# Projections with one plain float32 matmul for each product, and a third buffer for their weights

## The chip, the cores and the metric

One Trainium2 chip, all 8 cores, one launch. The metric is the time in microseconds (us) of the slowest core. Each core computes half of the tokens of one of the four sequences (256 rows of output), and does the work ahead of them over 512 rows, padded with zeros for the first half.

## The reference

Three layers one after the other, each on a layer-normed input and added to the stream: a quantised feed-forward layer (half weight), gated delta-rule attention, and the same feed-forward layer again. The change is in the attention's projections:

```python
x = x + 0.5 * ffn(layernorm(x), lut, gate_idx, up_idx, down_idx)
# attention, on x = layernorm(x): 4 x 512 tokens, HID = 512, H = 16 heads of 128
q = silu(conv(x @ Wq.T));  k = silu(conv(x @ Wk.T)) * SCALE;  v = silu(conv(x @ Wv.T))   # causal, 4 taps
a = sigmoid(x @ Wa.T + ba); beta = sigmoid(x @ Wb.T + bb);    g = sigmoid(x @ Wg.T)
o = delta_scan(q, k, v, a, beta)          # 512 sequential steps
x = x + (layernorm(o) * ln_w + ln_b) * g @ Wo.T
x = x + 0.5 * ffn(layernorm(x), ...)
```

All inputs and the output are float32.

## The kernel before

A core runs four stages, each a block of its own: `quantised_ffn` (L116), `projections` (L404), `scan` (L635) and `out_ffn`. A stage starts when all engines have ended the one ahead of it.

In `projections` every token of the core (512) is worked on. UNITS (L443) is the list of 80 units: 16 heads by the five matrices k, v, q, a, g (MATS, L399). A unit is one 128-column slice of one weight matrix against the transposed normalised input: KH = 4 products over the 512 input features, added up in one of six PSUM banks `pp`. k, v and a have 512 columns, q has 260 and g 256 (`cols`, L446).

The stage begins with DVE's statistics of the rows (`row_stats`), POOL's reciprocal root (L499), DVE's normalisation `xn` (L102, a helper that the first stage calls too), PE's transposes (L514), which wait for `xn_done`, and ACT's copies out of PSUM. Each transposed slice is copied twice: into `xh` as float32r, and into `xnT` as float32 (L557, L558). DVE subtracts them into `xl` (L603). PE then makes the small product for beta (L519), and waits for all of `xh` and `xl`.

The weights W[h] of a head (5 matrices, 1280 KB) lie in `w[h % 2]`, two buffers that are shared with the first stage: SP loads heads 0 and 1 there, behind the first store (L225 to L227), and ahead of the index load of the next round of its loop (L220). Later heads are loaded by ACT's queue (`load_w`, L541), issued in unit v of head h for head h+2. For every unit ACT copies the weights into `wh` as float32r (`split_w`, L546), one head ahead, and POOL subtracts them into `wl` (L505). PE does three passes for each product, low by high, high by low and high by high:

```python
passes = [(p[h % 2][:, i, k, :], q[:, k, lo:hi]) for k in range(KH) for p, q in ((wl, xh), (wh, xl), (wh, xh))]
```

For a unit of k, v or q, ACT opens the causal convolution (L578), DVE adds three taps (L628), ACT takes the sigmoid (L566) and DVE multiplies (L613). Units of a and g end with a sigmoid by ACT (L587, L590). SP stores the results of four heads at a time (L488), and the scan's loads (L821) come behind the last stores.

In `out_ffn`, L1508 multiplies the attention's output by Wo: 2 x 16 plain float32 products with 512 columns. L1527 makes gate and up of the last feed-forward layer: plain float32 products with 256 columns, 4 for each of 22 groups. In the first stage L306, L351, L342 and L363 make the weights from the table and the indices (`idx`, loaded by SP at L212).

Of the kernel before, what the change touches and what calls it, by code (L numbers as in the profile page):

```python
# [5 lines left out]
F32 = mybir.dt.float32  # L6
F32R = mybir.dt.float32r
# [4 lines left out]
ALU = mybir.AluOpType  # L12
ACT = mybir.ActivationFunctionType

CORES = 8
P = 128
# [38 lines left out]
def after(eng, sem, n):  # L55

    if n > 0:
        eng.wait_ge(sem, n)
# [57 lines left out]
def quantised_ffn(nc, xt, ident, x, lut, idx_d, gu_d, wd_d, W, w, w_in):  # L116


    with ExitStack() as ctx:
# [86 lines left out]
        @block.sync  # L206
        def _(sp):
            def load_idx(p):

                after(sp, bit_done, p - 1)  # L210
                after(sp, upper_done, 2 * (p - 1))
                sp.dma_start(idx[p % 2][:, 0:width(p)], idx_d[:, start(p):start(p) + width(p)]).then_inc(idx_in[p % 2], 16)  # L212

            sp.dma_start(lut_sb[:, :], lut.rearrange("(o k) -> o k", o=1).broadcast_to([P, LUT])).then_inc(lut_in, 16)
            load_idx(0)
            sp.dma_start(xt[:, :, :], x.rearrange("(t p) h -> p t h", p=P)).then_inc(x_in, 16)
            load_idx(1)
            for p in range(1, PIECES + 1):
                if p + 1 < PIECES:
                    load_idx(p + 1)  # L220
                q = p - 1
                sp.wait_ge(look, STEP * (q + 1))
                dst = gu_d[:, start(q):start(q) + width(q)] if q < OT else wd_d[:, start(q) - GU:start(q) - GU + width(q)]
                sp.dma_start(dst, lev[q % 2][:, 0, 0:width(q)]).then_inc(stored[q % 2], 16)
                if p == 1:  # L225
                    for h in range(2):
                        sp.dma_start(w[h][:, :, :, :], W[h]).then_inc(w_in[h], 16)  # L227
            for j in range(2):
                sp.wait_ge(stored[j], 16 * len(range(j, PIECES, 2)))
# [168 lines left out]

MATS = "kvqag"  # L399

BACK = K // 2 * 2


def projections(nc, xt, ident, w, w_in, x1, live, k_d, v_d, a_d, q_d, g_d, b_d, W, cw_d, ba, Wb, bb):  # L404
# [3 lines left out]
    with ExitStack() as ctx:  # L408
# [2 lines left out]
        M = len(MATS)  # L411
        xn = s_.sb("xn", [P, TT, HID])
        xnT = s_.sb("xnT", [P, KH, T])
        xh, xl = (s_.sb(n, [P, KH, T], F32R) for n in ("xh", "xl"))
        wh, wl = ([s_.sb(f"{n}{j}", [P, M, KH, P], F32R) for j in range(2)] for n in ("wh", "wl"))
        cw = s_.sb("cw", [P, H, 3, K + 1])
        bac = s_.sb("bac", [P, H])
        wb = s_.sb("wb", [P, KH, H])
# [16 lines left out]
        out = s_.sems("out", 2)  # L435
        b_out, x_out = s_.sem("b_out"), s_.sem("x_out")
        consts_done, stats, rstd_done, xn_done = (s_.sem(n) for n in ("consts_done", "stats", "rstd_done", "xn_done"))
        tp_done, tp_free, xh_done, xl_done = (s_.sem(n) for n in ("tp_done", "tp_free", "xh_done", "xl_done"))
        wh_done, wl_done = s_.sem("wh_done"), s_.sem("wl_done")
        b_mm, b_sig, b_done = s_.sem("b_mm"), s_.sem("b_sig"), s_.sem("b_done")  # L440
        proj_done, conv_open, taps, conv_done = (s_.sem(n) for n in ("proj_done", "conv_open", "taps", "conv_done"))
        gate_done, silu_done, sig_done = (s_.sem(n) for n in ("gate_done", "silu_done", "sig_done"))
# [51 lines left out]
        @block.gpsimd  # L494
        def _(pool):
            pool.memset(half[:, :], -0.5).then_inc(consts_done, 1)
            pool.wait_ge(consts_done, 1)
            pool.wait_ge(stats, 2 * TT + 1)
            pool.tensor_tensor(rstd[:, :], ve[:, :], half[:, :], ALU.pow).then_inc(rstd_done, 1)  # L499
            for n, (h, m) in enumerate(UNITS):  # L500

                i = MATS.index(m)
                pool.wait_ge(wh_done, n + 1)
                after(pool, proj_done, n - 2 * M + 1)
                pool.tensor_tensor(wl[h % 2][:, i, :, :], w[h % 2][:, i, :, :], wh[h % 2][:, i, :, :].bitcast(F32), ALU.subtract)\  # L505
                    .then_inc(wl_done, 1)

        @block.tensor
        def _(pe):
            pe.wait_ge(xn_done, TT)  # L510
            for k in range(KH):
                after(pe, tp_free, k - 1)
                for t in range(TT):
                    last = pe.transpose(tp[k % 2][:, t * P:(t + 1) * P], xn[:, t, k * P:(k + 1) * P], ident[:, :])  # L514
                last.then_inc(tp_done, 1)
            pe.wait_ge(tp_free, KH)
            pe.wait_ge(par_in, 16 * 5)
            for k in range(KH):
                last = pe.matmul(tp[0][0:H, :], wb[:, k, :], xnT[:, k, :], start=(k == 0), stop=(k == KH - 1))  # L519
            last.then_inc(b_mm, 1)  # L520
            pe.wait_ge(xh_done, KH)
            pe.wait_ge(xl_done, KH)
            for n, (h, m) in enumerate(UNITS):
                pe.wait_ge(wh_done, n + 1)
                pe.wait_ge(wl_done, n + 1)
                if n >= RP:

                    if UNITS[n - RP][1] in "kvq":
                        pe.wait_ge(conv_done, conv_no(n - RP) + 1)
                    else:  # L530
                        pe.wait_ge(sig_done, sig_no(n - RP) + 1)
                lo, hi = cols(m)
                i = MATS.index(m)
                passes = [(p[h % 2][:, i, k, :], q[:, k, lo:hi]) for k in range(KH) for p, q in ((wl, xh), (wh, xl), (wh, xh))]
                for j, (p, q) in enumerate(passes):
                    last = pe.matmul(pp[n % RP][:, 0:hi - lo], p, q, start=(j == 0), stop=(j == len(passes) - 1))  # L536
                last.then_inc(proj_done, 1)

        @block.scalar
        def _(act):  # L540
            def load_w(h):  # L541

                after(act, wl_done, M * (h - 1))
                act.dma_start(w[h % 2][:, :, :, :], W[h]).then_inc(w_in[h % 2], 16)

            def split_w(n):  # L546

                h, i = UNITS[n][0], n % M
                act.wait_ge(w_in[h % 2], 16 * (h // 2 + 1))
                after(act, proj_done, n - 2 * M + 1)  # L550
                act.activation(wh[h % 2][:, i, :, :], w[h % 2][:, i, :, :], ACT.Copy).then_inc(wh_done, 1)  # L551

            for n in range(M):
                split_w(n)
            for k in range(KH):
                act.wait_ge(tp_done, k + 1)
                act.activation(xh[:, k, :], tp[k % 2][:, :], ACT.Copy).then_inc(xh_done, 1)  # L557
                act.activation(xnT[:, k, :], tp[k % 2][:, :], ACT.Copy).then_inc(tp_free, 1)  # L558
            act.wait_ge(b_mm, 1)
            act.wait_ge(par_in, 16 * 5)  # L560
# [7 lines left out]
            for n, (h, m) in enumerate(UNITS):  # L568
                if m == MATS[0] and h % HC == 0 and h >= 2 * HC:

                    act.wait_ge(out[h // HC % 2], 16 * M * (h // HC // 2))
                act.wait_ge(proj_done, n + 1)
                lo, hi = cols(m)
                p = pp[n % RP][:, 0:hi - lo]
                if m in "kvq":
                    i = MATS.index(m)
                    after(act, silu_done, conv_no(n) - RY + 1)
                    act.activation(y[conv_no(n) % RY][:, 0:hi - lo], p, ACT.Identity,  # L578
                                   bias=cw[:, h, i, K:K + 1], scale=cw[:, h, i, K - 1:K]).then_inc(conv_open, 1)
                    if m in "vq":  # L580
                        gate(n - 1)
                    if m == "v" and h + 2 < H:
                        load_w(h + 2)
                else:
                    if m == "a":
                        gate(n - 1)
                        act.activation(res_of(h, m), p.rearrange("p (c t) -> p c t", t=SUP), ACT.Sigmoid,  # L587
                                       bias=bac[:, h:h + 1]).then_inc(sig_done, 1)
                    else:
                        act.activation(res_of(h, m), p.rearrange("p (c t) -> p c t", t=SUP), ACT.Sigmoid).then_inc(sig_done, 1)  # L590
                if h < H - 1:
                    split_w(n + M)

        @block.vector
        def _(dve):
            row_stats(dve, xt, TT, st, mv, ve, stats)
            dve.wait_ge(rstd_done, 1)
            row_norm(dve, xt, TT, mv, rstd, xn, xn_done)
            for k in range(KH):

                dve.wait_ge(tp_free, k + 1)
                dve.wait_ge(xh_done, k + 1)
                dve.tensor_tensor(xl[:, k, :], xnT[:, k, :], xh[:, k, :].bitcast(F32), ALU.subtract).then_inc(xl_done, 1)  # L603

            dve.wait_ge(b_sig, 1)
            dve.wait_ge(par_in, 16 * 5)
            dve.tensor_tensor(be[:, 0, :], be[:, 1, :], liv[:, :], ALU.mult).then_inc(b_done, 1)
# [1008 lines left out]
def program(nc, t):  # L1616
# [7 lines left out]
    with ExitStack() as ctx:  # L1624

        s_ = Space(nc, ctx, "ab")
        xt, ident = s_.sb("xt", [P, TT, HID]), s_.sb("ident", [P, P])
        w, w_in = [s_.sb(f"w{j}", [P, len(MATS), KH, P]) for j in range(2)], s_.sems("w_in", 2)
        quantised_ffn(nc, xt, ident, t["x"], t["lut"], t["idx"], gu_d, wd_d, t["W"], w, w_in)
        projections(nc, xt, ident, w, w_in, x1, t["live"], k_d, v_d, a_d, q_d, g_d, b_d, t["W"], t["conv"], t["ba"], t["Wb"], t["bb"])  # L1630

# [38 lines left out]
```

## Time and profile before

| | us |
|---|---|
| median of 3 runs | 1654.86 |
| lowest and highest | 1639.04 and 1689.0 |
| span of the profiled execution, slowest core (5) | 1639.5 |
| span of its fastest core (0) | 1609.6 |
| first projection pass to the end of the last, core 5 | 272.5 to 449.8 |

Of the span PE is busy for 77%, DVE for 73%, ACT for 41%, POOL for 35%. PE busy means that a matmul was in the array or on its way through it, so its share alone does not show how dense the stream is; the distance between starts does. PEclk, the granted clock, is a share of 2.4 GHz, and 0.50 is the lower level. An entry such as L536 is a line of the kernel; "x8" counts instructions. A plain float32 product stands in the trace as two matmul records, one of float32r as one.

### The profile page before, as it was taken

The numbers are of one execution on the slowest core, as the hardware profiler recorded it, in microseconds if no ns is written. First come the engines' busy times: TensorE is split into PE (matmuls) and PEld (weight loads), VectorE is DVE, ScalarE is ACT, GpSimd is POOL, SyncE is SP. The second block draws the span as 40 slices with busy tenths as digits, with TensorE's granted clock in tenths as the row PEclk, the third lists the DMA queues.
The fourth block names the chain that finished last, engine by engine and source line by source line (L and its number), as shares of the span: only waits on it lengthen the run. The fifth ranks groups of instructions, "written<-read, shape, count | busy, mean of one in ns | idle before, by whom it ended". The sixth has DMA issues, their size and how long they took to land. (4 is left out here: it accounts for less than half of the span.)

```text
span 1639.5 us, 17111 instructions; the slowest of 8 cores (1609.6 to 1639.5 us)
## 1 busy us (share of the span) xinstructions
PE 1262.0 (77%) x4592; PEld 727.7 (44%) x4592; DVE 1203.9 (73%) x3109; ACT 670.6 (41%) x1730; POOL 568.9 (35%) x667
## 2 busy tenths in 40 slices
PE   3777666999936888798897787877768768664999
PEld 1222224888802444454453444534434334231665
DVE  7999885766727774847846768789999899897310
ACT  8998973666504232233232332332423423220210
POOL 0000003555433431413413424266475573543100
PEclk8777777999956676768666888777887878765999
DMA  4222211578660110010110110101101011000900
GB/s 142 89 77 74 74 51 52 163 216 212 147 155 27 57 34 26 33 59 27 45 46 26 39 65 27 39 26 39 63 28 39 27 57 47 26 1 8 367 0 13
DMA packets 57182, 112.51 MB, mean 69 GB/s; under 512 B 4608, under 2 KB 37744, under 8 KB 52608
## 3 DMA queue, kind: packets, MB, share of 16 engines
q1 hardware_dynamic: 55072, 93.07, 18.2%
q10 hardware_dynamic: 2016, 18.35, 3.8%
q8 instruction: 38, 0.62, 0.2%
q14 instruction: 56, 0.46, 0.1%
HBM read 84.88 MB, written 26.53 MB: 68 GB/s over the span
## 5 line engine op out<-in xcount | busy, mean ns | idle before, releaser
L1240 DVE TENSOR_TENSOR sc_tmp<-sc_G,sc_r 128x56 f32<-128x56 f32 (+6 forms) x896 | 286.3, 331 | 14.2
L1247 DVE TENSOR_TENSOR sc_r<-sc_r,sc_tmp 128x56 f32<-128x56 f32 (+6 forms) x896 | 258.3, 301 | 13.3 <-issue 0.2
L923 POOL TENSOR_TENSOR sc_S<-sc_S,sc_Ab 128x1024 f32<-128x1024 f32 x28 | 66.4, 2373 | 361.4 <-PE sc_pZ L1010 284.9
L1060 PE MATMUL sc_pW<-sc_busy 128*128 128x512 bf16 x479 | 169.6, 499 | 21.9 <-DVE sc_S L1312 21.9
L1226 DVE TENSOR_TENSOR sc_z<-sc_zt,sc_pC 128x128 f32<-128x128 f32 (+5 forms) x126 | 50.4, 400 | 172.3 <-PE sc_pC L1024 169.6
L1137 ACT ACTIVATE sc_X<-sc_pX,sc_mask 64x16 f32<-64x16 f32 (+4 forms) x768 | 137.9, 274 | 41.3 <-PE sc_pX L984 39.9
L306 ACT ACTIVATE f_lev<-f_m,f_half_of,f_less 128x1024 uint16<-128x1024 int32 (+2 forms) x102 | 137.4, 1456 | 14.4 <-PE f_pgu L257 7.5
L257 PE MATMUL f_pgu<-f_xnT,f_lev 128*128 128x512 f32 (+1 forms) x176 | 106.2, 771 | 45.1 <-DVE f_lev L363 45.1
L505 POOL TENSOR_TENSOR pr_wl<-ab_w,pr_wh 128x512 fp32r<-128x512 f32 x80 | 103.2, 1301 | 85.0 <-ACT pr_wh L551 80.7
L628 DVE SCALAR_TENSOR_TENSOR pr_y<-pr_pp,pr_cw,pr_y 128x511 f32<-128x511 f32 (+1 forms) x144 | 95.0, 660 | 50.6 <-ACT pr_y L578 47.2
L876 POOL TENSOR_TENSOR sc_Dp<-sc_Dp,sc_a 128x64 f32<-128x64 f32 (+7 forms) x128 | 106.1, 829 | 45.2 <-DVE sc_WF L1259 28.3
L1024 PE MATMUL sc_pC<-sc_X,sc_wS 64*128 64x128 f32 (+4 forms) x192 | 73.5, 472 | 62.7 <-ACT sc_wS L1179 62.7
L1020 PE MATMUL sc_pC<-sc_ident,sc_W 128*64 128x128 f32 x96 | 33.1, 345 | 102.6 <-DVE sc_W L1257 102.6
L536 PE MATMUL pr_pp<-pr_xh,pr_wl 128*128 128x512 f32 (+2 forms) x320 | 111.2, 348 | 0.0
L536 PE MATMUL pr_pp<-pr_xl,pr_wh 128*128 128x512 f32 (+2 forms) x320 | 111.0, 347 | 0.0
L536 PE MATMUL pr_pp<-pr_xh,pr_wh 128*128 128x512 f32 (+2 forms) x320 | 110.9, 347 | 0.0
L954 PE MATMUL sc_pG<-sc_kk,sc_ones 128*128 128x448 f32 x128 | 91.0, 803 | 8.0 <-DVE sc_kk L800 4.2
L1053 PE MATMUL sc_pZ<-sc_wF,sc_kS 32*128 32x128 f32 x448 | 94.9, 340 | 0.0
L1060 PEld LDWEIGHTS sc_pW<-sc_busy 128*128 128x128 bf16 x479 | 54.9, 121 | 89.3 <-issue 65.9
L1158 ACT ACTIVATE sc_S<-sc_pZ 128x256 f32<-128x256 f32 x112 | 42.9, 383 | 123.2 <-PE sc_pZ L1053 123.2
L1179 ACT ACTIVATE sc_wS<-sc_pC 64x128 f32<-64x128 f32 x96 | 25.9, 269 | 164.8 <-PE sc_pC L1020 164.7
L1051 PE MATMUL sc_pZ<-sc_S,sc_ident 128*128 128x256 f32 x224 | 93.2, 505 | 0.0
(173 smaller groups left out, 2484.0 us busy)
## 6 DMA issues: line engine op xcount, KB each, us to landing
ab_w<-in_W ACTq DMA_DIRECT2D x14, 1280.0 KB, 7.5
sc_Ab<-al_d SPq DMA_DIRECT2D x15, 1024.0 KB, 4.7
sc_b<-b_d SPq DMA_DIRECT2D x16, 512.0 KB, 5.5
f_idx<-in_idx SPq DMA_DIRECT2D x15, 512.0 KB, 4.5
ou_gu<-gu_d SPq DMA_DIRECT2D x1, 5504.0 KB, 36.8
gu_d<-f_lev SPq DMA_DIRECT2D x10, 512.0 KB, 3.6
k_d<-pr_k SPq DMA_DIRECT2D x4, 1024.0 KB, 7.1
v_d<-pr_v SPq DMA_DIRECT2D x4, 1024.0 KB, 10.3
```

The costliest lines, as they stand in the source:

```text
L257: last = pe.matmul(bank[0:m, :], weight(o, mat, k), xnT[:, k, :], start=(k == 0), stop=(k == KH - 1))
L306: act.activation(words[:, h::2], m0[u][:, 0:w], ACT.Identity, bias=half_of[:, j, 0, h:h + 1], scale=less[:, j, h:h + 1]).then_inc(cand_don ...
L505: pool.tensor_tensor(wl[h % 2][:, i, :, :], w[h % 2][:, i, :, :], wh[h % 2][:, i, :, :].bitcast(F32), ALU.subtract)\
L536: last = pe.matmul(pp[n % RP][:, 0:hi - lo], p, q, start=(j == 0), stop=(j == len(passes) - 1))
L628: ins = dve.scalar_tensor_tensor(yt[:, j:wdt], p[:, 0:wdt - j], cw[:, h, i, K - 1 - j:K - j], yt[:, j:wdt], ALU.mult, ALU.add)
L876: pool.tensor_tensor(Dp[u][:, :, :, s - 1, s:], Dp[u][:, :, :, s, s:], av.broadcast_to([P, NB, N, BLK + 1 - s]), ALU.mult).then_inc(dp_ste ...
L1051: pe.matmul(u_bank(i), ident[:, :], S[g][:, i::TILE, :], start=True, stop=False)
L1053: last = pe.matmul(u_bank(i)[:, t * D:(t + 1) * D], kS[c % 2][at, g * TG + t, :], wF[g][at, t, :], start=False, stop=(t == TG - 1))
L1060: pe.matmul(pW[:, :], busy[:, 0:P], busy[:, :], start=True, stop=True)
L1137: ins = act.activation(dst[..., n, :], src[..., n, :], ACT.Copy, scale=mask_[:, n:n + 1])
L1240: dve.tensor_tensor(tmp[g][:, :, 0:m], f, r[u][:, HEADS[g], j * BLK + s:j * BLK + s + 1].broadcast_to([P, HG, m]), ALU.mult).then_inc(chai ...
L1247: dve.tensor_tensor(rb, rb, tmp[g][:, :, 0:m], ALU.add).then_inc(chain[g], 1)
```

## The change

Each product becomes one plain float32 matmul of `w` and `xnT`. The high and low halves of weights and input (`xh`, `xl`, `wh`, `wl`), the instructions that make them on ACT, POOL and DVE, and their semaphores go. `w` gets a third buffer (RW = 3). SP loads three heads in the first stage. PE waits for the weights themselves, once a head, and ACT issues the load for head h+2 in unit k of head h, with a wait for the products of head h-1.

```diff
@@ quantised_ffn, sync
                 if p == 1:
-                    for h in range(2):
+                    for h in range(RW):
                         sp.dma_start(w[h][:, :, :, :], W[h]).then_inc(w_in[h], 16)
@@ projections
+RW = 3
...
-        xh, xl = (s_.sb(n, [P, KH, T], F32R) for n in ("xh", "xl"))
-        wh, wl = ([s_.sb(f"{n}{j}", [P, M, KH, P], F32R) for j in range(2)] for n in ("wh", "wl"))
@@ gpsimd
-            for n, (h, m) in enumerate(UNITS):
-
-                i = MATS.index(m)
-                pool.wait_ge(wh_done, n + 1)
-                after(pool, proj_done, n - 2 * M + 1)
-                pool.tensor_tensor(wl[h % 2][:, i, :, :], w[h % 2][:, i, :, :], wh[h % 2][:, i, :, :].bitcast(F32), ALU.subtract)\
-                    .then_inc(wl_done, 1)
@@ tensor
-            pe.wait_ge(xh_done, KH)
-            pe.wait_ge(xl_done, KH)
             for n, (h, m) in enumerate(UNITS):
-                pe.wait_ge(wh_done, n + 1)
-                pe.wait_ge(wl_done, n + 1)
+                if m == MATS[0]:
+                    pe.wait_ge(w_in[h % RW], 16 * (h // RW + 1))
...
-                passes = [(p[h % 2][:, i, k, :], q[:, k, lo:hi]) for k in range(KH) for p, q in ((wl, xh), (wh, xl), (wh, xh))]
-                for j, (p, q) in enumerate(passes):
-                    last = pe.matmul(pp[n % RP][:, 0:hi - lo], p, q, start=(j == 0), stop=(j == len(passes) - 1))
+                for k in range(KH):
+                    last = pe.matmul(pp[n % RP][:, 0:hi - lo], w[h % RW][:, i, k, :], xnT[:, k, lo:hi], start=(k == 0), stop=(k == KH - 1))
                 last.then_inc(proj_done, 1)
@@ scalar
             def load_w(h):
 
-                after(act, wl_done, M * (h - 1))
-                act.dma_start(w[h % 2][:, :, :, :], W[h]).then_inc(w_in[h % 2], 16)
-
-            def split_w(n):
-
-                h, i = UNITS[n][0], n % M
-                act.wait_ge(w_in[h % 2], 16 * (h // 2 + 1))
-                after(act, proj_done, n - 2 * M + 1)
-                act.activation(wh[h % 2][:, i, :, :], w[h % 2][:, i, :, :], ACT.Copy).then_inc(wh_done, 1)
-
-            for n in range(M):
-                split_w(n)
+                after(act, proj_done, M * (h - RW + 1))
+                act.dma_start(w[h % RW][:, :, :, :], W[h]).then_inc(w_in[h % RW], 16)
+
             for k in range(KH):
                 act.wait_ge(tp_done, k + 1)
-                act.activation(xh[:, k, :], tp[k % 2][:, :], ACT.Copy).then_inc(xh_done, 1)
                 act.activation(xnT[:, k, :], tp[k % 2][:, :], ACT.Copy).then_inc(tp_free, 1)
...
-                    if m == "v" and h + 2 < H:
-                        load_w(h + 2)
+                    if m == "k" and 0 < h <= H - RW:
+                        load_w(h + RW - 1)
...
-                if h < H - 1:
-                    split_w(n + M)
@@ vector
-            for k in range(KH):
-
-                dve.wait_ge(tp_free, k + 1)
-                dve.wait_ge(xh_done, k + 1)
-                dve.tensor_tensor(xl[:, k, :], xnT[:, k, :], xh[:, k, :].bitcast(F32), ALU.subtract).then_inc(xl_done, 1)
-
@@ program
-        w, w_in = [s_.sb(f"w{j}", [P, len(MATS), KH, P]) for j in range(2)], s_.sems("w_in", 2)
+        w, w_in = [s_.sb(f"w{j}", [P, len(MATS), KH, P]) for j in range(RW)], s_.sems("w_in", RW)
```

## Rows read from the trace of the kernel before

**Rows 1.** Stretches: length, busy of PE, PEld, DVE, ACT, POOL; PEclk, DMA share, GB/s.

```profile
420.00:440.00 20.00, 20.00 (x112) 17.46 (x111) 15.59 (x24) 12.24 (x24) 10.81 (x9) 1.00 0.65 172
272.50:450.00 177.50, 177.34 (x961) 153.97 (x960) 126.07 (x194) 109.83 (x203) 96.31 (x75) 1.00 0.68 180
```

**Rows 2.** Timeline, PE, projections: start us, length us, engine, line, operation.

```profile
355.55 0.28 PE L536 MATMUL pr_pp<-pr_xh,pr_wl 128*128 128x260 f32 x1
...
358.35 0.39 PE L536 MATMUL pr_pp<-pr_xh,pr_wl 128*128 128x512 f32 x1
358.58 0.39 PE L536 MATMUL pr_pp<-pr_xl,pr_wh 128*128 128x512 f32 x1
...
366.61 0.28 PE L536 MATMUL pr_pp<-pr_xh,pr_wl 128*128 128x260 f32 x1
```

**Rows 3.** Groups by line, 272.5 to 450: busy us, mean ns, idle before, releaser.

```profile
L505 POOL TENSOR_TENSOR pr_wl<-ab_w,pr_wh 128x512 fp32r<-128x512 f32 x75 | 96.3, 1294 | 85.0 <-ACT pr_wh L551 80.7 <-PE pr_pp L536 4.3
```

**Rows 4.** Timeline, PE, plain float32 products of the last stage.

```profile
1545.41 27.63 PE L1508 MATMUL ou_po<-ou_wo,ou_og 128*128 128x512 f32 x64
...
1581.83 1.89 PE L1527 MATMUL ou_pm<-ou_xnT,ou_gu 128*128 128x256 f32 x8
1583.56 1.89 PE L1527 MATMUL ou_pv<-ou_xnT,ou_gu 128*128 128x256 f32 x8
```

**Rows 5.** Stretches, inside the products of L1527.

```profile
1580.00:1600.00 20.00, 20.00 (x95) 17.60 (x94) 2.53 (x6) 2.30 (x6) 0.00 (x0) 1.00 0.00 0
```

**Rows 6.** Tile `w`: landing of its loads.

```profile
DMA to landing us min/median/max: 5.6/7.5/11.2
```

**Rows 7.** Timeline, all engines, head of the projections.

```profile
254.78 6.87 POOL L505 TENSOR_TENSOR pr_wl<-ab_w,pr_wh 128x512 fp32r<-128x512 f32 x5
254.85 5.68 DVE L102 TENSOR_SCALAR pr_xn<-ab_xt,pr_mv,pr_rstd 128x512 f32<-128x512 f32 x4 [1.21 <-POOL pr_rstd L499]
...
260.58 1.97 PE L514 MATMUL pr_tp<-ab_ident,pr_xn 128*128 128x128 f32 x8 [11.08 <-DVE pr_xn L102]
...
266.14 6.43 PE L519 MATMUL pr_tp<-pr_xnT,pr_wb 128*16 128x512 f32 x8 [1.18 <-ACT pr_xnT L558]
272.51 0.50 PE L536 MATMUL pr_pp<-pr_xh,pr_wl 128*128 128x512 f32 x1
```

**Rows 8.** Line L102: durations ns min/median/max, first and last start.

```profile
L102 DVE TENSOR_SCALAR f_xn<-ab_xt,f_mv,f_rstd x4: 541/542/546, 14.5 to 15.9; 128x512 f32<-128x512 f32 x4
```

**Rows 9.** Stretches, head of the projections.

```profile
268.00:270.00 2.00, 2.00 (x4) 0.29 (x2) 0.00 (x0) 0.00 (x0) 0.00 (x0) 0.50 0.00 0
272.00:273.00 1.00, 1.00 (x4) 0.45 (x3) 0.00 (x0) 0.38 (x1) 0.00 (x0) 1.00 0.00 0
```

**Rows 10.** Timeline, SP's queue, from the projections' end to the scan's start.

```profile
448.04 0.51 SPq L488 DMA_DIRECT2D k_d<-pr_k  x1
...
465.69 0.35 SPq L821 DMA_DIRECT2D sc_k<-k_d  x1
```

**Rows 11.** Stretches, tail of the projections.

```profile
455.00:460.00 5.00, 0.00 (x0) 0.00 (x0) 0.00 (x0) 0.00 (x0) 0.00 (x0) 0.50 1.06 283
```

**Rows 12.** Timeline, SP's queue and DVE, second and third piece of the first stage.

```profile
32.11 0.43 SPq L212 DMA_DIRECT2D f_idx<-in_idx  x1
...
47.42 0.69 DVE L342 TENSOR_SCALAR f_m<-f_idx 128x1024 int32<-128x1024 int32 x1
49.05 7.31 DVE L363 COPY_PREDICATED f_lev<-f_bits,f_lev 128x4096 f32<-128x4096 uint8 x2 [0.94 <-ACT f_lev L306]
```

**Rows 13.** Tile `idx`: landing of its loads.

```profile
DMA to landing us min/median/max: 3.6/4.5/12.3
```

**Rows 14.** L536, the same row on cores 0 and 5; L1508, core 0, then 5.

```profile
L536 PE MATMUL pr_pp<-pr_xh,pr_wl x320: 277/389/499, 272.5 to 449.3; 128*128 128x512 f32 x96, 128*128 128x260 f32 x32, 128*128 128x256 f32 x32
...
L1508 PE MATMUL ou_po<-ou_wo,ou_og x64: 592/592/595, 1515.6 to 1542.6; 128*128 128x512 f32 x64
L1508 PE MATMUL ou_po<-ou_wo,ou_og x64: 592/592/595, 1545.4 to 1572.5; 128*128 128x512 f32 x64
```

More of the change, by code:

```diff
@@ L437, in projections @@
         consts_done, stats, rstd_done, xn_done = (s_.sem(n) for n in ("consts_done", "stats", "rstd_done", "xn_done"))
-        tp_done, tp_free, xh_done, xl_done = (s_.sem(n) for n in ("tp_done", "tp_free", "xh_done", "xl_done"))
-        wh_done, wl_done = s_.sem("wh_done"), s_.sem("wl_done")
+        tp_done, tp_free = s_.sem("tp_done"), s_.sem("tp_free")
         b_mm, b_sig, b_done = s_.sem("b_mm"), s_.sem("b_sig"), s_.sem("b_done")
```

## Prediction

> **What bounds the kernel now.** I read the page's time slices first, to find the stage that the diff touches (projections, about 250 to 465 us), then the busy time by stretches for it, then the timeline of each engine at its head and its tail. In the stretch from 272.5 to 450.0 us PE is busy for 177.3 of 177.5 us at a granted clock of 1.00, the upper of its two levels (2.4 GHz); in the sample of 20 us inside it, PE is busy for 20.00 [rows 1]. DVE has 126 us of work there, ACT 110, POOL 96: each has room. So this stage lasts as long as PE's stream of matmuls. The reader should see that the three passes for each product have no hole between them: a pass with 512 columns starts every 0.23 us, and the same pass of the next head comes 366.61 - 355.55 = 11.06 us later; 16 heads are 177.0 us [rows 2]. The work that makes the high and low halves runs on the engines with room: the 75 subtractions on POOL in this stretch cost 1.29 us each, and POOL waits 85 us for others [rows 3]. What the change takes from ACT and POOL inside the stage is thus off the path; what it does to PE is on it.
>
> **The price of a plain float32 product.** The trace has this operation elsewhere. L1508 does 2 x 16 plain products of 512 columns, each with its own weights, and the trace holds 64 records: two for a product. They fill 27.63 us, less the 0.59 us of the last one's own length, over 63 steps: 0.429 us a record, 0.858 us a product [rows 4]. For 256 columns L1527 starts its next group of 8 records, that is 4 products, after 1583.56 - 1581.83 = 1.73 us [rows 4], at a clock of 1.00 [rows 5]. Operands and shapes are those of the new line 534: 128x128 weights that change with each product, and a normalised, transposed input that moves.
>
> New head: k, v and a have 4 products of 512 columns each, 12 x 0.858 = 10.30 us; g has 4 of 256, 1.73 us; q has 4 of 260, 1.73 x 260/256 = 1.76 us. Sum 13.79 us, 16 heads 220.6 us. Against 177.0 us this is **+43.6 us**. In passes of 512 columns: before three of 0.227 us (0.68 us), after four of 0.2145 us (0.858 us). The new stream is a third longer in columns and gets back about 12 ns a pass. The row for 512 columns is close to its own floor, so I bound it only upwards: if each record here kept the 12 ns that each pass of before has over a pass of the new kind, 16 x 40 records would add 7.7 us.
>
> The Trainium skill, in "TensorE: Matmul & The Clock Gate", Back-to-back issue gap, puts the isolated spacing at N/2.4 ns plus 2.5 ns. As an estimate by that page the three old passes would come every 0.216 us rather than 0.23, the old stage would be about 166 us, and the change would cost some 54 us. The rows contradict it for the old passes [rows 2], so the sum goes by the rows.
>
> Do other engines or the weights become late? DVE needs 126/16 = 7.9 us for a head of 13.8 us, less where POOL is gone, and ACT drops the split. The load for head h+2 is now issued in unit k of head h, by ACT, whose wait there (all of head h-1 done) is already met, because ACT has just waited for a later product. Nothing queues behind it. It has over 20 us to the first use, and loads landed in 5.6 to 11.2 us [rows 6]. I cost it at nothing; the cover is PE's own stream, and to break it a load would have to take twice the longest seen.
>
> **The head of the stage.** Before, POOL's five first subtractions begin at 254.78 us, and DVE's four normalisations run at the same time, 5.68 us for four; PE's transposes wait for them until 260.58 [rows 7]. The same DVE operation, on the same shape, with POOL idle in the first stage, took 0.542 us against 1.48 us here [rows 8]. With POOL's work gone I expect some 2.2 us instead of 5.7: -3.5 us. ACT copies each transposed bank once rather than twice, so the step from the first transpose to the small product L519 (5.56 us now, 260.58 to 266.14) loses about 0.8 us: the two copies at its end, less what the transposes themselves need. DVE's low half of the input also goes; it lies under L519 already. Against this stands the clock: it is at 0.50 until about 271 us and at 1.00 from 272 on [rows 9], after PE has run without a hole since 266.14. If the stream starts 4.3 us earlier and the clock rises as late as now, up to half of that is lost again. I take a loss of 1.0, so **-3.3 us** for the head. Ends: -0.4 us (DVE not slowed by POOL, clock late) and -7.5 us (clock up before L519, whose 6.43 us would be 3.4).
>
> **The tail of the stage.** After the last product five stores of 4 MB drain; the first is issued at 448.04 and the next stage's first load at 465.69 [rows 10], with the DMA engines full and 283 GB/s moved [rows 11]. The store of k hangs on the end of unit v and then on DVE. What follows unit v on PE lengthens from 5.7 us to 1.76 + 3.43 + 1.73 = 6.9 us, so stores start 1.2 us earlier relative to PE's end: **-1.2 us** (0 to -2.4).
>
> **The third buffer.** Its first load, another 1280 KB, is issued on SP's queue in the first stage, ahead of the index load issued at 32.11 us [rows 12]. At 283 GB/s it takes 4.6 us. The longest landing of an index load is 12.3 us [rows 13]; I take it to be this one, which lies behind two weight loads. It would land at 44.4, and now at 49.0. DVE uses it from 47.42 and would then be done with that step at 49.7; its next step starts now at 49.05, held back by ACT [rows 12]. So **+0.6 us**, ends 0 and +4.6. SP's next store is queued behind these issues by 0.6 us at most and is not yet due.
>
> **Sum.** 43.6 - 3.3 - 1.2 + 0.6 = +39.7 us. The profiled execution's span is 1639.5 us, which makes 1679 us, 2.4% more. The runs shown have a median of 1654.86 and a lowest of 1639.04 us, so the profiled one is at the bottom of them. The same addition gives 1679 on the lowest and 1695 on the median; I predict **1690 us**, nearer to the median.
>
> **The rivals.** (a) My forecast, over 2% slower (more than 33 us, about what a measurement of this kernel can tell from no change): chance 0.62.
>
> (b) Not slower beyond what can be told: the scan comes out shorter by chance of the clock. Cores 0 and 5 start their last group of projection passes at the same 449.3 us, but the first L1508 at 1515.6 us on core 0 and 1545.4 us on core 5 [rows 14]: with the same instructions the scan spreads over 30 us. The scan starts 39 us later against whatever sets the clock's steps. If the slowest core gains 7 us or more there, the total is below +33 us. For it speaks the spread; against it that the slowest of eight cores is counted, and that a gain is as likely as a loss. Price: 7 to 15 us, so +25 to +33 us, 1680 to 1688 on the median. The head's far end (-7.5 us) would do more than half of it too. Chance 0.28.
>
> (c) Faster: the stage would have to have been bound by the split work. PE's 20.00 of 20 us in the sample is against it [rows 1]. If half of the passes vanished without a price, so that a product cost two passes, the stage would be 16 x 6.9 = 110 us and the total 1588 us; the two records of a plain product, each 0.429 us [rows 4], all but exclude it. Chance 0.02.
>
> (d) Much slower: the denser stream is granted less clock. Every 0.1 of clock lost over the 220.6 us costs 22 to 25 us. The plain products at the kernel's end ran at 1.00 for 20 us without a hole [rows 5], and the old stream for 177 us, which speaks against it; nothing shows the new stream for 220 us. At 0.9 it gives +64 us, 1719 us. Chance 0.08. The Trainium skill's "TensorE: Matmul & The Clock Gate", Part 1, states the like as a rule: once three cores of a die run dense matmuls, a peak-current limit takes them to 13/16 of the clock. As an estimate by it this stage would take 272 us, 51 us more. The trace disagrees for the old stream, as dense on eight cores at 1.00 [rows 1].
>
> **How the numbers follow.** The likeliest is +40 us. The bounds of the terms are +43.6 to +51.3 for the stream, -0.4 to -7.5 for the head, 0 to -2.4 for the tail, 0 to +4.6 for the load; they will not all fall on one side, so the sum lies between +34 and +50. With the 15 us between lowest and median as the unsure base, and the scan's spread, the range is 1664 to 1722 us. From the cases: slower by over 2%: 0.62 + 0.08 = 0.70; within 2%: 0.28; faster: 0.02.
>
> **What would show it.** PE's line 534 with 640 records, 0.43 us apart for 512 columns, the first pass of a head 13.8 us after that of the head before, and PE busy without a hole for about 221 us: the main term. L102 of this stage at about 0.54 us instead of 1.48, and the first projection some 4 us earlier: the head. The scan's first load about 14.5 us after the last product: the tail. The forecast is wrong if a head takes less than 13 us, if the clock in the stage is not 1.00, or if the time between the scan's first load and the first L1508 changes by more than 10 us.

## The result, and the profile after

| us | before | changed |
|---|---|---|
| median of the first runs | 1651.73 (4 runs) | 1681.39 (4 runs) |
| lowest and highest | 1639.04 and 1689.0 | 1672.25 and 1711.85 |
| ratio to before, 95% interval | | 1.020 (1.0153 to 1.0248) |
| the same in two later sets of runs | | 1.0232 (1.0142 to 1.0322), 1.021 (1.0139 to 1.0281) |
| span of the profiled execution, slowest core | 1639.5 (core 5) | 1676.9 (core 3) |

The changed kernel is slower: three ratios between 1.020 and 1.023, which is 33 to 38 us of 1650. That is on the very line of 2%: each interval reaches to both sides of it. 1690 us was predicted, within 1664 to 1722; the time lies in the range.

In some executions some cores had a lower granted clock, whatever the kernel; the medians hold all executions, the ratios leave out those in which one die was slower for it, and a stage time is a mean over the cores that never had a clock of 0.81 in that stage, unless the text says otherwise. Each comes from the first or last start in the rows of the lines named:

| mean over cores, us | before | changed | difference | predicted |
|---|---|---|---|---|
| last `xt` addition of the first stage starts (L395) | 249.65 | 249.86 | +0.2 | +0.6 |
| from there to the first projection pass | 22.97 | 17.11 | -5.9 | -3.3 |
| first to last projection pass starts | 177.05 | 220.37 | +43.3 | +43.6 |
| last pass to the scan's first load | 16.28 | 14.64 | -1.6 | -1.2 |
| the scan's first load | 465.95 | 501.98 | +36.0 | +39.7 |
| scan, to the first product by Wo | 1064.4 | 1062.0 | -2.4 | 0 |
| from there to the end | 94.0 | 94.0 | 0.0 | 0 |

The page of the changed kernel has one group for the projections, line 525 (the prediction calls it 534), in place of three of L536 and of POOL's L505; its line rows and the stretch (columns as in [rows 1]) are:

```profile
L525 PE MATMUL pr_pp<-pr_xnT,ab_w 128*128 128x512 f32 (+2 forms) x640 | 220.7, 508 | 0.0
```

```profile
L525 PE MATMUL pr_pp<-pr_xnT,ab_w x640: 379/592/697, 269.4 to 489.8; 128*128 128x512 f32 x96, 128*128 128x260 f32 x32, 128*128 128x256 f32 x32
```

```profile
270.00:480.00 210.00, 210.00 (x609) 115.45 (x608) 112.49 (x182) 70.14 (x122) 0.00 (x0) 1.00 0.50 144
```

The reader should see the 640 records from 269.4 to 489.8 us, 220.4 us from first to last start, without a hole and at a clock of 1.00. A plain product stands in them as two records, so 640 records are 320 products. DVE, ACT and above all POOL have even more room than in [rows 1], and it buys nothing here. The head of the stage, in the timeline of core 3, answers to [rows 7]:

```profile
257.57 1.92 DVE L102 TENSOR_SCALAR pr_xn<-ab_xt,pr_mv,pr_rstd 128x512 f32<-128x512 f32 x4 [1.20 <-POOL pr_rstd L498]
...
259.55 3.77 PE L506 MATMUL pr_tp<-ab_ident,pr_xn 128*128 128x128 f32 x16 [7.32 <-DVE pr_xn L102]
...
264.00 5.47 PE L511 MATMUL pr_tp<-pr_xnT,pr_wb 128*16 128x512 f32 x8 [0.69 <-ACT pr_xnT L537]
...
269.40 2.84 PE L525 MATMUL pr_pp<-pr_xnT,ab_w 128*128 128x512 f32 x6
```

and its stretches, with the clock as the third value from the end, to [rows 9]:

```profile
264.00:266.00 2.00, 2.00 (x3) 0.43 (x4) 0.00 (x0) 1.25 (x1) 0.00 (x0) 0.50 0.00 0
266.00:268.00 2.00, 2.00 (x3) 0.30 (x2) 0.00 (x0) 0.00 (x0) 0.00 (x0) 0.56 0.00 0
268.00:269.00 1.00, 1.00 (x4) 0.20 (x2) 0.00 (x0) 0.00 (x0) 0.00 (x0) 1.00 0.00 0
```

From the first normalisation to the first transpose it is 1.98 us (before 5.73), from there to the small product 4.45 (5.56), and from there to the first pass 5.40 (6.37). The clock is up nearly 4 us after the small product begins, where before it took nearly 6. That holds for all eight cores of both profiles.

SP's queue at the end of the stage, the answer to [rows 10]:

```profile
487.02 0.51 SPq L487 DMA_DIRECT2D k_d<-pr_k  x1
...
504.29 0.34 SPq L792 DMA_DIRECT2D sc_k<-k_d  x1
```

In the first stage the index load stands behind three weight loads. The timeline of SP and DVE, then the tile's landings, answer to [rows 12, 13]:

```profile
34.59 1.79 SPq L212 DMA_DIRECT2D f_idx<-in_idx  x1
...
51.23 0.69 DVE L342 TENSOR_SCALAR f_m<-f_idx 128x1024 int32<-128x1024 int32 x1 [1.80 <-DMA f_idx<-in_idx]
51.84 7.24 DVE L363 COPY_PREDICATED f_lev<-f_bits,f_lev 128x4096 f32<-128x4096 uint8 x2
```

```profile
DMA to landing us min/median/max: 3.3/4.2/16.6
```

It lands 16.6 us after its issue (16.9 were forecast), DVE waits 1.80 us for it, and the next step is held up by about 0.9 us: 6.1 us from the start of DVE's first levels to the start of the selection (45.74 to 51.84), and 5.24 in the kernel before.

The scan spreads as before, but other cores are the late ones. The scan's first load starts at 498.9 us on core 7 and 504.3 on core 3, and the first product by Wo at

```profile
L1479 PE MATMUL ou_po<-ou_wo,ou_og x64: 592/592/595, 1550.9 to 1577.9; 128*128 128x512 f32 x64
L1479 PE MATMUL ou_po<-ou_wo,ou_og x64: 592/592/595, 1582.8 to 1609.9; 128*128 128x512 f32 x64
```

on core 7 and on core 3: 1052.0 against 1078.5 us of scan. Before, they took 1070.6 and 1061.9. The mean over the eight cores and the largest (1079.7 before, 1078.5 after) did not move.

### The profile page after: what moved, and what is told of

Same layout as the page of the kernel before. It is cut to its first block and busy times, and to the rows that moved or that the text cites. A ratio compares the mean times of both kernels' runs of the same rounds, so it can differ in the third digit from the quotient of the medians.

```text
span 1676.9 us, 16092 instructions; the slowest of 8 cores (1642.5 to 1676.9 us)
## 1 busy us (share of the span) xinstructions
PE 1315.9 (78%) x4272; PEld 699.8 (42%) x4272; DVE 1190.3 (71%) x3105; ACT 631.2 (38%) x1646; POOL 465.7 (28%) x587
## 5 line engine op out<-in xcount | busy, mean ns | idle before, releaser
L1211 DVE TENSOR_TENSOR sc_tmp<-sc_G,sc_r 128x56 f32<-128x56 f32 (+6 forms) x896 | 280.4, 325 | 14.2
L1218 DVE TENSOR_TENSOR sc_r<-sc_r,sc_tmp 128x56 f32<-128x56 f32 (+6 forms) x896 | 265.1, 308 | 13.2
L525 PE MATMUL pr_pp<-pr_xnT,ab_w 128*128 128x512 f32 (+2 forms) x640 | 220.7, 508 | 0.0
L525 PEld LDWEIGHTS pr_pp<-pr_xnT,ab_w 128*128 128x128 f32 x640 | 121.5, 190 | 99.7 <-issue 92.7
L1024 PEld LDWEIGHTS sc_pZ<-sc_wF,sc_kS 32*128 32x128 f32 x448 | 70.2, 221 | 48.2 <-issue 48.2
L257 PEld LDWEIGHTS f_pgu<-f_xnT,f_lev 128*128 128x128 f32 (+1 forms) x176 | 42.0, 246 | 109.6 <-issue 65.0
```

The costliest lines, as they stand in the source:

```text
L257: last = pe.matmul(bank[0:m, :], weight(o, mat, k), xnT[:, k, :], start=(k == 0), stop=(k == KH - 1))
L525: last = pe.matmul(pp[n % RP][:, 0:hi - lo], w[h % RW][:, i, k, :], xnT[:, k, lo:hi], start=(k == 0), stop=(k == KH - 1))
L1024: last = pe.matmul(u_bank(i)[:, t * D:(t + 1) * D], kS[c % 2][at, g * TG + t, :], wF[g][at, t, :], start=False, stop=(t == TG - 1))
L1211: dve.tensor_tensor(tmp[g][:, :, 0:m], f, r[u][:, HEADS[g], j * BLK + s:j * BLK + s + 1].broadcast_to([P, HG, m]), ALU.mult).then_inc(chai ...
L1218: dve.tensor_tensor(rb, rb, tmp[g][:, :, 0:m], ALU.add).then_inc(chain[g], 1)
```

## The experiments

My theory: the stage lasts as long as PE's column stream, and the head follows POOL, ACT and the clock. Rivals: the float32 kind has a cost of its own; the third buffer costs; the scan's clock takes or gives the difference.

### A fourth float32r pass

The end of the line that lists the passes:

```diff
-... for p, q in ((wl, xh), (wh, xl), (wh, xh))]
+... for p, q in ((wl, xl), (wl, xh), (wh, xl), (wh, xh))]
```

> The kernel before with a fourth float32r pass for each product (low by low), everything else kept. It tells apart whether the lost time is the length of PE's column stream or something in the float32 kind. Theory (PE's stream is the stage): a head takes 4/3 x 11.06 = 14.75 us, 16 heads 236 us, 59 us more than before, in the profile and in the total (about 1.036 of before); the first pass starts where it does before, near 272.6 us. Rival (the stage pays for float32, the POOL and ACT work hides more than PE's count says, or the scan's clock takes the difference back): the stage grows by well under 59 us, or the total by less than 45 us.

Measured: 1722.01 us, ratio 1.0423 (1.0265 to 1.0582). In the row of the line, core 4, the first of the four passes and the last:

```profile
L536 PE MATMUL pr_pp<-pr_xl,pr_wl x320: 277/389/500, 273.5 to 509.1; 128*128 128x512 f32 x96, 128*128 128x260 f32 x32, 128*128 128x256 f32 x32
...
L536 PE MATMUL pr_pp<-pr_xh,pr_wh x320: 279/389/395, 274.3 to 509.4; 128*128 128x512 f32 x96, 128*128 128x260 f32 x32, 128*128 128x256 f32 x32
```

235.9 us from first to last start, as on all six cores at a clock of 1.00: 58.9 us more than three passes, where 59 were forecast. The total grows by 44 to 96 us, an interval that holds the 59. With four float32r passes for each product the stage takes 236 us, and with one plain float32 product 220.4: the float32 kind carries no penalty over four passes, it is the cheaper way of making them. (That a plain product counts as four is read from its time: each of its two records takes 0.429 us, near twice the 0.216 of a bf16 pass below.) The change loses since it makes four for three.

### The third buffer

The changed kernel with `RW = 2`.

> The changed kernel with RW = 2, so the load for head h+1 is issued in unit k of head h and two heads are loaded in the first stage. It measures the third buffer. Theory: the third buffer buys little; a load then has about 10.3 us from the end of unit k to the first use, and landed in 5.6 to 16 us, so a few of the 14 loads are late by up to 5 us each: the stage is 5 to 20 us longer than with three buffers, while the index wait of the first stage (1.8 us on core 3) goes. Rival (the third buffer costs by its extra load and gives nothing): the stage stays at 220 to 221 us and the whole comes 2 us earlier.

Measured: 1734.07 us, with a stage of 244 us in the mean over all cores. The clock in it was 0.81 for part of the stage on every core, so this run doesn't tell. PE waited 0 to 3.7 us a core for loads. (The 8.2 us in the expectation of the second run with two buffers, and the 11 us in that of the third, add to PE's wait on a core the wait of its weight loads, which lies at the same time.)

> The changed kernel once more, beside the kernel before on the same chip, to narrow the ratio and as the base for the next run. By the stage times of the first profile (scan's first load 36 us later, scan and last stage unchanged in the mean over the cores) the ratio is 1.022; by the forecast 1.024; if the scan's clock took part of it back for good, it is 1.018 or less.

Measured: 1692.21 us, ratio 1.0232 (1.0142 to 1.0322), on the forecast.

> The changed kernel with two weight buffers, on the same chip as the changed kernel itself. In the earlier run the granted clock in the projections was 0.81 for half of the stage on every core, so its total says nothing of the buffers; PE's waits for weight loads were 0 to 8.2 us a core. Theory: with the clock at 1.00 the stage takes 221 to 228 us, the waits being all of the difference to the changed kernel, and the total lies 1 to 6 us above the changed kernel's. Rival (two buffers bring the lower clock, or cost more than PE's waits show): the total lies 20 us or more above it again.

Measured: 1713.82 us, ratio 1.0354 (1.0301 to 1.0406), 22 us above the changed kernel beside it by the medians and 20 by the ratios, whose intervals just overlap; but on the four cores at 1.00 the stage took 221 to 223 us. The total spoke for the rival, the stage for the theory, so the pair was run again, on another chip:

> The changed kernel with two weight buffers a third time, since its totals so far (1734 and 1714 us) lie above the changed kernel's by more than PE's waits of 1 to 11 us a core explain, and both profiles fell into executions with the lower clock in the stage. Theory: on cores at a clock of 1.00 throughout, the stage takes 221 to 225 us against 220.4, scan and last stage as ever, and the total lies within 8 us of the changed kernel's on the same chip. Rival (two buffers cost elsewhere too): 15 us or more above.

> The changed kernel on the same chip, as the base of the three runs beside it, and to narrow its own ratio to the kernel before: 1.018 to 1.025 by all so far.

Measured: 1681.73 us with two buffers (1.0212, 1.0176 to 1.0249), 1685.24 with three (1.021, 1.0139 to 1.0281). No core of either profile had a clock of 0.81; the stage took 225.6 us with two buffers and 220.4 with three. The waits for loads on core 5 with two buffers (total us, times, longest):

```profile
PEld pr_pp L525 <- DMA ab_w<-in_W: 8.5, 3, 3.2
PE pr_pp L525 <- DMA ab_w<-in_W: 7.3, 3, 2.8
```

So the third buffer takes 5.2 us out of the stage, the low end of the 5 to 20 us that I gave it ahead of the first of these runs. PE's waits for loads are 3.8 of them in the mean over the cores. On cores 4, 6 and 7 the clock fell to 0.50 for 3.4 us besides, on core 6 at 394.1 us, right behind a wait of 1.99 us that ended at 393.89. The totals don't show the gain reliably: 22 us in one pair, none in the other. What made the totals of the earlier pair differ by more than the stage does stays open; the clock of 0.81, in both profiles there and in neither here, is the suspect, not shown.

### POOL's work put back

The changed kernel with five POOL subtractions behind the reciprocal root, on other data.

```diff
+            for i in range(M):
+                pool.tensor_tensor(junk[:, i, :], xt[:, i % TT, :], xt[:, (i + 1) % TT, :], ALU.subtract)
```

> The changed kernel with five POOL subtractions of 128x512 put back right behind POOL's reciprocal root (on other data, read by nobody). It tells apart what moved the first projection 5.6 us forward. Theory (POOL's subtractions slow DVE's normalisation): L102 of this stage goes from 0.54 back to about 1.48 us each, and the first projection starts 3.5 to 4 us later than in the changed kernel, near 270.7 us in the mean over the cores instead of 267.0. Rival (the second copy by ACT, or the clock, made the gain): L102 stays at 0.54 us and the first projection near 267.

Measured: 1685.53 us, in a single run. Timeline of core 0:

```profile
255.32 6.87 POOL L501 TENSOR_TENSOR pr_junk<-ab_xt 128x512 f32<-128x512 f32 x5
255.40 5.68 DVE L102 TENSOR_SCALAR pr_xn<-ab_xt,pr_mv,pr_rstd 128x512 f32<-128x512 f32 x4 [1.21 <-POOL pr_rstd L499]
261.13 3.77 PE L509 MATMUL pr_tp<-ab_ident,pr_xn 128*128 128x128 f32 x16 [11.09 <-DVE pr_xn L102]
```

DVE's four normalisations are back at 5.68 us (1.48 each on every core), and the head at 20.5 us in the mean instead of 17.1: +3.4 us. The first pass starts at 270.0 (270.7 forecast). POOL beside it is what slows DVE, and it does so on other data too: in the kernel before POOL read weights, here it reads `xt`, and the slowing is the same. Up to the first transpose it costs 3.75 us; the clock gives 0.4 back, as the small product takes 5.2 us to the first pass on seven cores (3.5 on core 3) instead of 5.4.

### POOL's first subtraction later, three passes kept

```diff
+                if n == 0:
+                    pool.wait_ge(xn_done, TT)
                 pool.wait_ge(wh_done, n + 1)
```

> The kernel before with one more wait: POOL's first subtraction waits until DVE's normalisation is done. Three passes stay. If the theory on the head holds, L102 takes 0.54 us, PE's transposes start 3.5 us earlier, the first pass starts near 269 us instead of 272.6, and the total is some 3 to 4 us less than before (0.998), too little for the total to show it beyond doubt; the profile's stage times decide. Rival (POOL's low halves then come late): the first passes wait for POOL, with holes between them, and nothing is gained; POOL has 10 us for its first subtraction of 1.3 us, so I don't expect it.

Measured: 1649.2 us, ratio 1.001 (0.9953 to 1.0068): no difference in the total, in which a gain of 6 us would be 0.996. Timeline of core 4:

```profile
256.39 1.91 DVE L102 TENSOR_SCALAR pr_xn<-ab_xt,pr_mv,pr_rstd 128x512 f32<-128x512 f32 x4 [1.21 <-POOL pr_rstd L499]
258.36 1.97 PE L516 MATMUL pr_tp<-ab_ident,pr_xn 128*128 128x128 f32 x8 [7.32 <-DVE pr_xn L102]
258.38 7.50 POOL L507 TENSOR_TENSOR pr_wl<-ab_w,pr_wh 128x512 fp32r<-128x512 f32 x5 [2.03 <-DVE pr_xn L102]
...
263.92 4.91 PE L521 MATMUL pr_tp<-pr_xnT,pr_wb 128*16 128x512 f32 x8 [1.18 <-ACT pr_xnT L560]
268.76 0.50 PE L538 MATMUL pr_pp<-pr_xh,pr_wl 128*128 128x512 f32 x1
```

The head takes 17.7 us on the six cores at 1.00, 5.3 less than before, more than the 3.5 forecast: the small product itself shrinks from 6.43 to 4.91 us, as its later part runs at the upper clock. The stream behind it keeps its 177.1 us, and POOL is late for nothing. So most of the head's gain needs no plain float32. On the other two cores the clock rose to 0.81 only, and the step took 5.9 us.

### Halves in bf16

> The kernel before with its high and low halves kept as bf16 instead of float32r, three passes as before; the halves carry fewer bits. It asks where the 12 ns lie that a float32r pass takes beyond N/2.4 GHz. A bf16 matmul of 512 columns starts every 0.216 us in the last stage of the kernel before. Theory (the extra belongs to the float32r pass and its weight load): passes come every 0.216 and 0.111 us, the stage takes 167 us instead of 177, the total is 0.994 of before. Rival (any change of weights costs it): passes stay at 0.227 us, the stage at 177.

Measured: 1650.93 us, ratio 1.0016 (0.9963 to 1.007), where 0.994 was forecast: the total doesn't show a gain, and its interval leaves the forecast out. In the rows of core 2:

```profile
L536 PEld LDWEIGHTS pr_pp<-pr_xh,pr_wh x320: 97/98/98, 271.6 to 437.7; 128*128 128x128 bf16 x160
L536 PE MATMUL pr_pp<-pr_xh,pr_wh x320: 272/379/379, 271.8 to 437.8; 128*128 128x512 bf16 x96, 128*128 128x260 bf16 x32, 128*128 128x256 bf16 x32
```

The stage takes 166.5 us on the four cores at 1.00, as forecast (167), with passes 0.216 us apart and weight loads of 0.098 us instead of 0.188. The scan's first load comes 13 us earlier on them. Why the total has none of it stays open: the other four cores of the profile had 0.81 for part of the stage (182 and 190 us), and the scan took 1072 us in the mean instead of 1064. So the 12 ns that a float32r pass takes beyond the others are real and go with its type. That the longer weight load causes them is only likely: a plain float32 load is as long (0.190 us), but has twice the time to hide under.

### Two passes

The pass with the weights' low halves is left out, and POOL's subtractions with it. Each product lacks that part. The end of the line that lists the passes:

```diff
-... for p, q in ((wl, xh), (wh, xl), (wh, xh))]
+... for p, q in ((wh, xl), (wh, xh))]
```

> The kernel before without the pass of the weights' low halves: two float32r passes (high by low, high by high), no low halves of the weights, no POOL subtractions; ACT's high halves stay. It leaves out a part of each product. It asks how far PE's stream sets the stage, and what is next. Theory: PE alone would need 16 x (24 x 0.227 + 16 x 0.119) = 118 us; DVE's 126 us of work in the stage shrinks to about 119 without POOL beside it and becomes an equal bound. Stage 120 to 130 us instead of 177, head 4 to 5 us shorter, total 50 to 60 us less than before (0.965). Rival (a hidden wait of ACT or DVE sets the stage as soon as PE is shorter): the stage stays above 140 us.

Measured: 1621.49 us, ratio 0.9809 (0.9772 to 0.9846), where I had 0.965. The stage took 157 us in the mean over all cores: the rival, not my 120 to 130. The waits of core 0:

```profile
PE pr_pp L528 <- ACT pr_wh L543: 24.6, 23, 2.4
...
ACT pr_wh L543 <- DMA ab_w<-in_W: 12.3, 6, 3.3
```

With PE's stream a third shorter, PE waits for ACT's rounding of the weights, and ACT for the loads. On every core the clock also fell from 1.00 to 0.50 within the stage, one to three times for 3.4 or 6.8 us (on core 0 once, at 414.0 us). Then a third buffer for the weights as well (loads for head h+3 in unit v of head h):

> Two float32r passes (the weights' low halves left out, as in the run before) with a third buffer for the weights: SP loads three heads in the first stage, and ACT issues the load for head h+3 in unit v of head h. In the run with two buffers the stage took 157 us: PE waited 22 to 25 us for ACT's high halves, ACT 12 us for the loads (core 0 and 1). Theory (the third buffer is worth most where PE's stream is short): ACT's waits for loads go to 2 us or less, the stage takes 140 to 148 us, the total is 9 to 17 us below the run with two buffers, about 0.973 of the kernel before. Rival (ACT's queue, not the loads, sets the pace): the stage stays above 152 us.

Measured: 1621.59 us, ratio 0.9868 (0.981 to 0.9925), on another chip than the run with two buffers. The total shows no gain from the third buffer, where 9 to 17 us were forecast. In the stage it is worth 7.5 us: ACT's waits for loads are gone, and the clock stays at 1.00 from the first pass to the last; but 149.6 us remain, between the two forecasts. On core 0 there remains

```profile
PE pr_pp L528 <- ACT pr_wh L543: 17.6, 15, 1.2
```

which points at ACT's queue, in which a rounding stands behind waits for DVE. The last run tests it: the rounding moved to POOL, which waits for the normalisation first. The line itself, against the run before:

```diff
-                act.activation(wh[h % 2][:, i, :, :], w[h % 3][:, i, :, :], ACT.Copy).then_inc(wh_done, 1)
+                pool.tensor_copy(wh[h % 2][:, i, :, :], w[h % 3][:, i, :, :]).then_inc(wh_done, 1)
```

> The same with the rounding of the weights moved from ACT to POOL (80 copies of 128x512; a POOL subtraction of that size took 1.29 us). It tells whether ACT's queue is what is left. Theory: PE no longer waits behind ACT's waits for DVE; PE's 118 us and DVE's 119 us set the stage, 122 to 132 us, total about 0.963 of the kernel before. Rival (the loads, 38 MB in the stage at some 285 GB/s, or POOL beside DVE, whose multiplications then take 1.1 instead of 0.68 us): the stage stays at 135 us or more.

Measured: 1609.22 us, ratio 0.975 (0.9689 to 0.981), where I had 0.963. It is the fastest of all, at the price of the part left out; of the kernels with all three parts of each product none was measurably faster than the one before. Stretch, group and waits of core 0:

```profile
270.00:400.00 130.00, 118.81 (x619) 98.58 (x618) 112.65 (x180) 64.44 (x120) 44.76 (x70) 1.00 0.83 233
```

```profile
L505 POOL CAST pr_wh<-ab_w 128x512 fp32r<-128x512 f32 x70 | 45.1, 681 | 81.9 <-DMA ab_w<-in_W 71.8 <-PE pr_pp L535 9.7 <-issue 0.4
```

```profile
PE pr_pp L535 <- DVE pr_y L616: 7.1, 8, 1.1
PE pr_pp L535 <- POOL pr_wh L505: 4.1, 4, 1.2
```

The stage takes 134.3 us, 15.3 less than with the rounding on ACT, 2 us over my bound and just under the rival's. PE is busy for 119 of 130 us and DVE for 113, DMA engines at 0.83; which of them holds the rest was not tested. The scan's first load starts at 422.9 us, 43.1 us before that of the kernel before: 2.6% of 1650, near the 2.5% of the ratio.

## Why the prediction was right, and where it missed

**The stream (+43.6 us): right.** It measured +43.3. The rows of L1508 and L1527 gave the price of a plain float32 product, and the fourth float32r pass showed that it is the number of passes that counts. The estimate by the Trainium skill's "TensorE: Matmul & The Clock Gate", Back-to-back issue gap, would have been 54 us, 11 too many; its formula fits the bf16 passes (0.216 us) and misses the float32r ones.

**The head (-3.3 us): mis-sized, -5.9.** Two of its terms were near: DVE without POOL beside it -3.75 us for -3.5, and the single copy -1.1 for -0.8. The term that failed is "I take a loss of 1.0" for the clock. It was a gain of 1.0: the small product took 5.40 us to the first pass instead of 6.37. The clock did not rise at the same moment as before but with PE's work, and earlier in it: 8.2 us after PE's first transpose instead of 11.3. In the three-pass kernel with POOL later the same term was worth 1.5. The size of the term is not fixed: in the first run with two buffers, whose head is that of the changed kernel, the same step took 4.3 us on two cores, 5.4 on two and 6.1 on four; the 4.3 and the 6.1 came on cores whose clock rose to 0.81. What sets the moment is not shown. My range for the head (-0.4 to -7.5) held it; the value within was chosen towards the wrong end. That POOL slows DVE was shown by putting its work back.

**The tail (-1.2 us): right in kind, 0.4 short**, with -1.6. That it goes with the length of the last units was not tested by itself, but fits the other kernels: with four passes it was 14.0 us, with two it grew to 21.

**The third buffer (+0.6 us): right in mechanism.** The load lands when forecast, and the next step is 0.9 us later on core 3. The mean of the first stage's end moved by 0.2 us, in a spread of 3 to 5 us between cores, so the stage's end doesn't confirm the term. What the buffer is worth, 5.2 us in the stage, the prediction did not price: it asked only whether three buffers are enough, and they were.

**The sum.** Forecast +39.7 us, measured +36.0 at the scan's first load; 36.0 of 1651 is 1.0218, within the three ratios. The missing 3.7 us are the head's 2.6, the tail's 0.4, the stream's 0.3 and the first stage's 0.4. From 1690 to the measured 1681.4 it is 8.6 us; the other 4.9 are no term of the sum but the base, a choice between the lowest and the median of three runs 15 us apart. That the total came within 9 us is in part luck.

**The chances.** 0.70 for over 2% was too sure. The head did most to bring the time to the line, and an interval of 1.0153 to 1.0248 doesn't tell the sides apart.

**Rival (b), the scan's clock:** the cores' scans moved by -19 to +17 us each, and their mean and their longest by -2 and -1 us. On single cores that is more than the 10 us which the prediction named as a sign of being wrong. The sign was set too tight for one core, since two profiles of the changed kernel itself differ by as much (core 1: 1061.7 and 1041.4 us). It is noise on the slowest core, and gave nothing back. **Rival (c), faster:** excluded by the result, and by the fourth pass, which lengthened the stage by its full 58.9 us. Its price was wrong too: a stage of 110 us is 6.9 us a head, where DVE's work alone is 7.4 (112.49 us in the stretch of 210 above), and with two passes for each product the stage took 134 to 157. **Rival (d), less clock for the denser stream:** not in the first profile of the changed kernel, but seen later, and with the old stream as well (below). No run shows it to be a price of the change; whether one stream meets it more often than the other is not known.

## What to carry to other kernels

Price a change of number format by passes through the array, from a row of the same kernel that already does it: three float32r passes at 0.227 us beat one plain float32 product at 0.858 us, as long as PE's stream bounds the stage. Work of an idle engine is free only where it slows no engine that others are waiting for: POOL's subtractions cost nothing for 170 us of this stage, and 3.75 us in the 6 in which everything waited for DVE's normalisation, and a single wait moves them. A third buffer for loads is worth more where the stream is short: it took 5.2 us out of a stage with 13.8 us a head, and 7.5 out of one with 9.8, part of it clock in both.

## What the runs showed of the hardware

**The clock has a third level, 0.81.** In the second run of the changed kernel, two cores of the same execution, the same stretch, core 0 and then core 4:

```profile
280.00:380.00 100.00, 100.00 (x289) 54.72 (x288) 51.99 (x84) 33.00 (x58) 0.00 (x0) 1.00 0.49 150
280.00:380.00 100.00, 100.00 (x240) 53.04 (x239) 43.92 (x72) 27.30 (x47) 0.00 (x0) 0.81 0.40 121
```

Same work, 289 against 240 records in 100 us. Cores 4 to 7 had the 0.81 there, and their stage took 241 to 246 us instead of 220. It came with three passes too (cores 2 and 3 with POOL later: 192.6 us instead of 177); it lasted 90 to 158 us and took cores in pairs (0 and 1, 2 and 3, 4 and 5, 6 and 7). On most of these cores it was there already at the end of the first stage (0.81 from 250 to 251 us on cores 4 to 7 here), ahead of a fall to 0.50, and came in place of 1.00 at the next rise; on cores 6 and 7 of the first run with two buffers it began at 361 us, in the middle of the stream. Six of the fourteen profiles have it, with three passes, with four, with bf16 and with plain float32. In the first profile of either kernel all eight cores ran their stream, of 177 and of 220 us, at 1.00. The Trainium skill, "TensorE: Matmul & The Clock Gate", Part 1, has a peak-current limit at 13/16 that takes a whole die, once three of its cores run dense matmuls, for as long as they do. The level agrees (0.81). The rest does not: two cores of a die had it while the other two ran at 1.00, most cores left it with the stream still running, and in the eight other profiles no core had it.

**A POOL copy is cheaper than a POOL subtraction.** 128x512 elements took 0.68 us as a cast and 1.29 us as a subtraction of two tensors, and DVE's products beside the cast took 0.70 to 0.76 us, where those of unit v, beside the subtraction, took 1.08 to 1.14 (0.68 alone).

**A float32r pass of 512 columns starts every 0.227 us, a bf16 pass every 0.216, a record of a plain float32 product, of which each has two, every 0.429.** All three at a granted clock of 1.00, with other weights for each pass or record.
